# All engine loops written out, and the causal attention's weighted sum in four column tiles with values stationary

### Which function is being tuned?

```python
x = x + _L0_xattn_ref(_layernorm(x), ctx, ctx)      # 8 heads, no mask
x = x + _L0_ffn_ref(_layernorm(x), w_up, w_down)    # ternary weights, Hadamard transforms
x = x + _L1_xattn_ref(_layernorm(x), ctx, ctx)      # the causal attention:
x = x + _L1_ffn_ref(...)

# x: (64, 128, 512); in _L1_xattn_ref, 16 heads of 32:
scores = jnp.einsum('bhqd,bhkd->bhqk', qh, kh) / math.sqrt(hd)
scores = jnp.where(causal[None, None], scores, -10000.0)
attn = jax.nn.softmax(scores, axis=-1)
out = jnp.einsum('bhqk,bhkd->bhqd', attn, vh)
```

### What was edited?

Every hardware loop becomes a Python loop, so all steps are written out with constants in the place of registers. In the causal attention the product of a head now holds the values (128x32) as stationary operand and streams the transposed exponentials (128 columns); the four heads of a part go to the four column tiles and give the result with channels on partitions. When a batch is whole, ScalarE copies it to `oT` in the midst of the last part's exponentials (`turn_out`), TensorE turns it back with four transposes into the same bank, and VectorE reads it there as before.

```diff
@@ -86,15 +86,9 @@
         return self.turn * 3 + (self.k + ahead) // 2
 
 
-def run_steps(eng, first, loop_from, loop_to, last, body):
-
-    assert (loop_to - loop_from) % 6 == 0
-    for k in range(first, loop_from):
-        body(Step(0, k))
-    with eng.Fori(0, (loop_to - loop_from) // 6) as turn:
-        for k in range(6):
-            body(Step(turn, loop_from + k))
-    for k in range(loop_to, last + 1):
+def run_steps(eng, first, last, body):
+
+    for k in range(first, last + 1):
         body(Step(0, k))
 
 
@@ -290,7 +284,7 @@
                             sp.dma_start(Q[i][n * D:(n + 1) * D, :, :], q_split[:, i, part, :]).then_inc(Q_loaded[i], 16)
                     for n, part in enumerate((0, 1, 0, 1, 2, 0)):
                         sp.dma_start(K[i][n * D:(n + 1) * D, :, :], k_split[:, i, part, :]).then_inc(K_loaded[i], 16)
-            run_steps(sp, -8, 2, 116, 126, step)
+            run_steps(sp, -8, 126, step)
             for b in range(FIRST):
                 sp.wait_ge(ffn.recip_done, b + 1)
                 sp.dma_start(ffn.recips[b], ffn.recip[:, b, :]).then_inc(ffn.recips_stored[b], 16)
...
@@ -584,14 +578,7 @@
 
 def pipeline(eng, n, depth, body, lead=8, ahead=0):
 
-    assert n % 8 == 0 and depth <= lead + 1
-    turns = (n - ahead - lead) // 8
-    for k in range(lead):
-        body(At(0, k, n))
-    with eng.Fori(0, turns) as turn:
-        for k in range(lead, lead + 8):
-            body(At(turn, k, n))
-    for k in range(lead + 8 * turns, n + depth):
+    for k in range(n + depth):
         body(At(0, k, n))
 
 
@@ -1038,6 +1025,7 @@
         masked = sb("masked", [128, 4, H], F32)
         total, recip = sb("total", [128, 4, H], F32), sb("recip", [128, 4, H], F32)
         PT = [sb(f"PT{i}", [128, H, 128], F32) for i in range(2)]
+        oT = sb("oT", [128, 2, CK, 128], F32)
         masked_v, o_sum, o_norm = sb("masked_v", [128, C], F32), sb("o_sum", [128, 2, C], F32), sb("o_norm", [128, C], F32)
         x3 = sb("x3", [128, 2, C], F32)
         identf, identb = sb("identf", [128, 128], F32), sb("identb", [128, 128], BF16)
@@ -1047,7 +1035,7 @@
 
         s_ps = ps("s_ps", [128, 2, 2, 512], F32)
         pT_ps = [ps(f"pT_ps{i}", [128, G, 128], F32) for i in range(2)]
-        bank_a, bank_b = ps("bank_a", [128, CK, 128], F32), ps("bank_b", [128, C], F32)
+        bank_a, bank_b = ps("bank_a", [128, CK, 128], F32), ps("bank_b", [128, CK, 128], F32)
 
         const_in, const_ready, far_turned = sem("const_in"), sem("const_ready"), sem("far_turned")
...
@@ -1086,7 +1074,7 @@
                                      ctxT[b].rearrange("(c r) k -> r c k", r=128)[h * D:(h + 1) * D]).then_inc(k_loaded[i], 16)
                 if t.exists(1):
                     b, i = t.batch(1), t.slot(1, 4)
-                    at_least(held, o_filled, b - 3)
+                    at_least(held, oT_filled, b - 3)
                     sp.dma_start(V[i][:, :], ctx[b]).then_inc(v_loaded[i], 16)
                 if t.exists(4):
                     b, i = t.batch(4), t.slot(4, 2)
@@ -1193,7 +1181,7 @@
                         dve.wait_ge(o_filled, b + 1)
                         dve.wait_ge(masked_v_done, b + 1)
                         at_least(dve, o_norm_done, b - 1)
-                        dve.tensor_tensor(o_sum[:, i, :], bank_b[:, :], masked_v[:, :], ALU.add).then_inc(o_sum_done, 1)
+                        dve.tensor_tensor(o_sum[:, i, :], bank_b[:, :, :].rearrange("p c d -> p (c d)"), masked_v[:, :], ALU.add).then_inc(o_sum_done, 1)
                     if t.exists(3) and c % 2 == 0:
                         b, i = t.batch(3), t.slot(3, 2)
                         dve.wait_ge(pT_filled, b * CK + c + 1)
@@ -1283,6 +1271,13 @@
                         last.then_inc(pT_filled, 1)
                         if c > 0:
                             products(t, 3, c - 1)
+                    if t.exists(4) and c == 0:
+
+                        b, i = t.batch(4), t.slot(4, 2)
+                        pe.wait_ge(oT_done, b + 1)
+                        for k in range(CK):
+                            last = pe.transpose(bank_b[:, k, :], oT[:, i, k, :], identf[:, :])
+                        last.then_inc(o_filled, 1)
                     if t.exists(3) and c == 0:
 
                         b = t.batch(3)
@@ -1305,10 +1300,10 @@
                 pe.wait_ge((pT_even_done, pT_odd_done)[c % 2], b * 2 + c // 2 + 1)
                 for g in range(G):
                     h = c * G + g
-                    last = pe.matmul(bank_b[:, h * D:(h + 1) * D], PT[i][:, h, :], V[t.slot(back, 4)][:, h * D:(h + 1) * D],
+                    last = pe.matmul(bank_b[g * D:(g + 1) * D, c, :], V[t.slot(back, 4)][:, h * D:(h + 1) * D], PT[i][:, h, :],
                                      start=True, stop=True)
                 if c == CK - 1:
-                    last.then_inc(o_filled, 1)
+                    last.then_inc(oT_filled, 1)
             pipeline(pe, B, 5, step)
 
         @block.scalar
@@ -1333,6 +1328,8 @@
                             at_least(act, pT_filled, (b - 1) * CK)
                             at_least(act, total_done, b - 3)
                         for g in range(G):
+                            if g == 2 and c == CK - 1 and t.exists(3):
+                                turn_out(t)
                             h = c * G + g
                             act.activation(P[:, i, h, :], s_ps[:, c % 2, g // 2, g % 2 * 128:g % 2 * 128 + 128], ACT.Exp, scale=SCALE, bias=bias[:, i, h:h + 1],
                                            accum_out=sums[:, t.slot(2, 4), h:h + 1]).then_inc(exp_done, 1)
@@ -1340,6 +1337,15 @@
 
                             at_least(act, masked_v_done, b - 3)
                             act.activation(masked[:, t.slot(2, 4), :], bias[:, i, :], ACT.Exp, bias=cols[:, 1:2]).then_inc(masked_done, 1)
+                if t.exists(3) and not t.exists(2):
+                    turn_out(t)
+
+            def turn_out(t):
+
+                b, i = t.batch(3), t.slot(3, 2)
+                act.wait_ge(oT_filled, b + 1)
+                at_least(act, o_filled, b - 1)
+                act.activation(oT[:, i], bank_b[:, :, :], ACT.Copy).then_inc(oT_done, 1)
             pipeline(act, B, 5, step)
 
 
@@ -1375,12 +1381,7 @@
 
 def units(eng, body):
 
-    for k in range(2):
-        body(Unit(0, k, 0), Unit(0, k, 1), Unit(0, k, -1))
-    with eng.Fori(0, 3) as q:
-        for k in range(2, 6):
-            body(Unit(q, k, 0), Unit(q, k, 1), Unit(q, k, -1))
-    for k in range(14, 17):
+    for k in range(Unit.UNITS + 1):
         body(Unit(0, k, 0), Unit(0, k, 1), Unit(0, k, -1))
 
 
@@ -1513,7 +1514,7 @@
                     for b in range(4):
                         load_first(b)
                     for b in range(NB):
-                        if not isinstance(u.q, int):
+                        if u.eight() < 6:
 
                             held.wait_ge(y_done, u.n() * NB + (b + 1))
                             sp.dma_start(X[i][:, b, :], x[(u.eight() + 2) * NB + b]).then_inc(x_loaded[i][b // 4], 16)
```

More of the change, by code:

```diff
@@ L374, in step @@
                                        ALU.mult, ALU.add).then_inc(v_done, 1)
-            run_steps(pool, -6, 4, 118, 126, step)
+            run_steps(pool, -6, 126, step)
             pool.memset(w_half[:, :], 0.5).then_inc(preset, 1)
@@ L439, in step @@
                     dve.reciprocal(ffn.recip[:, b, :], ffn.sums[:, b, :]).then_inc(ffn.recip_done, 1)
-            run_steps(dve, -7, 1, 115, 125, step)
+            run_steps(dve, -7, 125, step)
             dve.wait_ge(w_total_filled, 1)
@@ L522, in step @@
                         last.then_inc(pv_done, 1)
-            run_steps(pe, -2, 2, 122, 128, step)
+            run_steps(pe, -2, 128, step)
         @block.scalar
@@ L559, in _ @@
                 act.dma_start(Q[0][n * D:(n + 1) * D, :, :], q_split[:, 0, part, :]).then_inc(Q_loaded[0], 16)
-            run_steps(act, -1, 4, 124, 129, step)
+            run_steps(act, -1, 129, step)
 class At:
@@ L1060, in causal_attention @@
             sem, ("qT_filled", "qT_done", "s_filled", "max_done", "bias_done", "exp_done", "masked_done"))
-        pT_filled, pT_even_done, pT_odd_done, o_filled, mv_filled, shift_done = map(
-            sem, ("pT_filled", "pT_even_done", "pT_odd_done", "o_filled", "mv_filled", "shift_done"))
+        pT_filled, pT_even_done, pT_odd_done, oT_filled, oT_done, o_filled, mv_filled = map(
+            sem, ("pT_filled", "pT_even_done", "pT_odd_done", "oT_filled", "oT_done", "o_filled", "mv_filled"))
         total_done, recip_done, masked_v_done, o_sum_done, o_norm_done, x3_done = map(
```

### What did one profiled run look like?

The page is one execution under the profiler, slowest core; times in us unless marked ns, Lnnn a source line. Parts: engine busy times, 40 slices in busy tenths (PEclk is TensorE's granted clock), DMA queues, the critical chain, the costliest instruction groups (busy, mean ns, idle before and its releaser), DMA issues. The chain is left out here.

```text
span 3829.6 us, 86995 instructions
## 1 busy us (share of the span) xinstructions
PE 3609.2 (94%) x24901; PEld 1966.3 (51%) x24963; DVE 2830.3 (74%) x4445; ACT 2527.7 (66%) x6353; POOL 1738.6 (45%) x2148
## 2 busy tenths in 40 slices
PE   6999999999999999699999979999998999999997
PEld 1222222222222222387777857777776666556664
DVE  7888888888888889587777757777775555464645
ACT  3777777777777777577667747777764554545454
POOL 5444444444444442466666625545453233342524
PEclk9999999999999999899999989999998999999998
DMA  7777777777777776333333323333451022120402
GB/s 131 122 121 121 123 123 122 123 122 123 124 123 122 123 123 138 116 112 107 109 102 110 100 65 104 106 100 108 143 164 57 1 70 65 48 86 8 128 1 78
DMA packets 344162, 389.93 MB, mean 102 GB/s; under 512 B 58640, under 2 KB 223120, under 8 KB 343952
## 3 DMA queue, kind: packets, MB, share of 16 engines
q1 hardware_dynamic: 316464, 352.03, 41.8%
q10 hardware_dynamic: 27488, 35.41, 3.7%
HBM read 200.65 MB, written 84.93 MB: 75 GB/s over the span
## 5 line engine op out<-in xcount | busy, mean ns | idle before, releaser
L535 ACT ACTIVATE a_P<-a_ring_ps 128x512 f32<-128x512 f32 x2048 | 1085.3, 604 | 386.1 <-PE a_ring_ps L483 383.0
L391 DVE TENSOR_REDUCE a_neg_max<-a_max_ps 128x2 f32<-128x1024 f32 x1024 | 1200.3, 1219 | 170.8 <-PE a_max_ps L503 147.9
L503 PE MATMUL a_max_ps<-a_K,a_Q 96*128 96x512 bf16 x2048 | 621.7, 385 | 32.9 <-DMA a_Q<-a_q_split 24.9
L483 PE MATMUL a_ring_ps<-a_Q,a_K 98*128 98x512 bf16 x2048 | 618.2, 383 | 4.2 <-DMA a_Q<-a_max_rows 2.1
L520 PE MATMUL a_pv_ps<-a_P,a_V 128*32 128x512 f32 x4096 | 545.8, 605 | 1.8 <-ACT a_out_sb L540 1.8
L483 PEld LDWEIGHTS a_ring_ps<-a_Q,a_K 98*128 98x128 bf16 x2048 | 157.0, 96 | 657.8 <-ACT a_P L535 585.1
L1337 ACT ACTIVATE c_P<-c_s_ps,c_bias 128x128 f32<-128x128 f32 x1024 | 363.4, 377 | 52.3 <-DVE c_bias L1182 46.4
L330 POOL TENSOR_SCALAR a_var_eps<-a_mean_var 128x1 f32<-128x1 f32 x64 | 12.2, 190 | 645.3 <-DVE a_mean_var L407 645.2
L503 PEld LDWEIGHTS a_max_ps<-a_K,a_Q 96*128 96x128 bf16 x2048 | 182.4, 98 | 213.9 <-DVE a_neg_max L391 46.4
L1177 DVE TENSOR_REDUCE c_neg_max<-c_s_ps 128x4 f32<-128x512 f32 x256 | 176.7, 690 | 135.0 <-PE c_s_ps L1272 134.4
L1308 PE MATMUL c_bank_b<-c_V,c_PT 128*128 128x32 f32 x2048 | 253.1, 268 | 2.8 <-DVE c_PT L1200 2.8
(11 more groups left out here) (268 smaller groups left out, 7053.2 us busy)
## 6 DMA issues: line engine op xcount, KB each, us to landing
a_K<-a_k_split SPq DMA_DIRECT2D x384, 128.0 KB, 7.1
a_Q<-a_q_split SPq DMA_DIRECT2D x378, 128.0 KB, 4.6
heads_out<-a_out_sb ACTq DMA_DIRECT2D x128, 256.0 KB, 4.6
w_first_in<-in_x_dram SPq DMA_DIRECT2D x112, 256.0 KB, 3.5
w_second_in<-in_ctx_dram SPq DMA_DIRECT2D x64, 256.0 KB, 4.1
w_third_in<-in_ctxT_dram SPq DMA_DIRECT2D x64, 256.0 KB, 4.1
x<-b_x SPq DMA_DIRECT2D x64, 256.0 KB, 2.0
c_x_in<-x SPq DMA_DIRECT2D x64, 256.0 KB, 3.5
```

What stands on the lines that cost most here:

```text
L391: dve.tensor_reduce(neg_max[:, p, 2 * u:2 * u + 2], max_ps[u % 2][:, :, :], AX.X, ALU.max, negate=True).then_inc(max_taken, 1)
L483: pe.matmul(ring(s, use_of(k))[:, :], K[i][:, h, n:n + 128], Q[i][:, h, :], start=True, stop=True).then_inc(scores_filled, 1)
L503: last = pe.matmul(max_ps[u % 2][:, j, :], Q[i][0:KROW, h, m:m + 128], K[i][0:KROW, h, :], start=True, stop=True)
L535: act.activation(P[p][k // NT][:, k % NT, :], ring(s, use_of(k))[:, :], ACT.Exp, scale=SCALE).then_inc(exp_done, 1)
```

### How long did it take before?

| | |
|---|---|
| time, median of 3 (lowest to highest) | 3835.23 us (3833.32 to 3836.39) |
| profiled execution: its time, its span | 3831.43 us, 3829.6 us |
| busy in the span: PE, PEld, DVE, ACT, POOL | 3609.2, 1966.3, 2830.3, 2527.7, 1738.6 us |
| instructions in the span | 86995 |
| causal attention's weighted sum (L1308), first to last start | 2271.9 to 2927.4 us |
| PE busy in 100 to 1300 us (first stage) | 1187.92 of 1200 us |
| PE busy in 3000 to 3200 us (last stage) | 189.61 of 200 us |
| fetches of instructions, both queues | 210 packets, 2.48 MB, 0.3% of the DMA engines' time |

### Did it help?

Change in run time: -1.7%.

The changed kernel takes 3766.29 us (median of four, 3760.96 to 3779.81) against 3835.81 us (3833.32 to 3842.69): ratio 0.9827, 95% interval 0.9809 to 0.9845, 69.5 us less. The profiled execution was the slowest of the four, 3779.81 us.

The account below looks back on a forecast made before the run. The prediction took TensorE to bound the causal attention at 10.2 us a batch, ScalarE next at 9.6 us. Taking 38 us (product) and 2 us (loops) from the time before gave about 3795 us, between 3755 and 3826.

Parts of the forecast that it names:

- 38 us from the new product: Causal attention: the new weighted sum saves 0.6 us a batch over 64 batches, 38 us less.
- Loops are worth 2 us, since TensorE is as full inside them as outside: All loops: writing them out gives little, an estimated 2 us, chiefly in the last stage.
- The last stage has gaps, and a little of the loops' gain lies there: Last stage: TensorE has gaps there, so most of the loops' estimated 2 us falls there.
- Late instruction fetches could slow the first stage: First stage: late fetches, with split exponentials, cause some 20 us of stalls against 5 gained, 3850 us; chance of slower 0.08.
- A pass with the values stationary costs 45 to 60 ns: Causal attention's weighted sum: a 128-column pass in column tiles costs 45 to 60 ns, some 1.7 us a batch.
- The four transposes cost 0.66 us a batch as said: Causal attention: turning the result back adds four TensorE transposes of 158 ns, 0.6 us a batch.
- 0.4 was said: Causal attention: TensorE waits about 0.4 us, as products, copy, transposes back, addition and next scores follow one another.
- The first quarter of a step gains nothing, and ScalarE sets 9.6 us: Causal attention: no gain in the first quarter of a batch, and ScalarE sets 9.6 us a batch.
- the 0.6 us forecast: Causal attention: the saving expected per batch, 0.6 us, multiplied by 64 batches.

### Why the total was right and its terms were wrong

The prediction gave 3795 us (3755 to 3826), faster, with 38 us from the new product and 2 us from the loops. Measured were 3766 us, 69.5 us less than before. The direction was right. That the total fell within the range is luck, as both terms missed, in opposite ways. **The main cause of the gain is the writing out of the loops:** that alone, with the old weighted sum, gave 56 us (3834.6 to 3778.6 us), and the second stage alone 49 us (to 3785.2 us). The new product adds 12 us.

- *Loops are worth 2 us, since TensorE is as full inside them as outside.* Wrong, and the step that failed is where it was read: in windows of the causal attention, where TensorE was at 40 of 40 us and could not show what a loop costs. In the second stage it was at 186 of 200 us. Two costs are found there, of about the same size. One is paid at the jump back: VectorE stands 3 us at the head of its loop body for nothing that the profile names, that step lasts 12.5 to 14.6 us, and a jump costs 4.2 us in all, 21 us for five. At three of the five TensorE's granted clock also fell to 0.5 for 3.4 us behind the idle time, by my estimate 3 x 1.7 = 5 of the 21 us. The other is paid in every looped step: 9.60 us away from the jumps, where a written-out step takes 9.15, so 21 us for 48 steps. Where one operation waits for the one ahead of it on the same engine, the engine idles 0.26 us looped and 0.04 us written out (VectorE's `b_v` behind `b_amax`); that such waits make up the 0.44 us a step is likely and not isolated. With 3 turns of 16 steps in the place of 6 turns of 8, two jumps back were left for five and 24 of the 49 us were gone (3808.9 us), while looped steps away from the jumps still took 9.56 us.
- What a jump back waits for was not isolated. Packets of an instruction queue come bunched at these jumps, and singly, one some halfway, between them. The Trainium skill, page "Runtime: NRT & Kernel Launch", section "Instruction fetch mechanics", states that a taken branch to code outside the window held on the chip "forces a DMA fetch of the target page before execution can continue". The bunches and the 3 us fit it; that the fetch itself is the stall, and which engine's fetch is the first, no run here isolates. A fetch at a jump need not cost time: in the kernel before, the causal attention's loop fetched nothing from 2400 to 2800 us, and with only the second stage written out the same loop fetched 26 packets on one queue there. The longest wait for nothing that the profile names was 0.8 us in that stretch, and the step took 10.19 us both times, with TensorE full.
- *The last stage has gaps, and a little of the loops' gain lies there.* Right in place, wrong in size: it took 890 to 895 us looped and 871 to 873 us written out.
- *Late instruction fetches could slow the first stage.* It was told as the way to the other side, and the slower stage is there: with the first stage's loops put back the changed kernel took 3750.0 us, 16 us less. In the kernel before, that stage fetched no instruction from 160 us on to about 1500 us; written out it fetches 108 packets there, and a group of heads takes 12.00 us for 11.85. No large group of instructions was longer. TensorE was idle 25 us of 1200 for 12, as its weight loads waited 46 times for the small transfer of row maxima into `Q` (44.8 us), which they did not do there with the stage looped. Why that transfer comes late, and whether the fetches delay it, stays open. The sum should have had the loss as a term.
- *A pass with the values stationary costs 45 to 60 ns.* Right: 67.3 / 1264 = 53 ns, from 122 ns. The four transposes cost 0.66 us a batch as said. The first weight load of them waits 0.37 us for ScalarE's copy, where 0.4 was said, though TensorE's matmuls pause only 0.13 us of it (5.3 us in 40 steps).
- *The first quarter of a step gains nothing, and ScalarE sets 9.6 us.* Too good: 10.08 us. Between the first scores of consecutive parts, in one step each:

| part, us | 0 | 1 | 2 | 3 | step |
|---|---|---|---|---|---|
| before | 3.10 | 2.21 | 2.67 | 2.21 | 10.19 |
| changed | 3.54 | 1.75 | 2.81 | 1.98 | 10.08 |
| row maxima in PSUM | 3.55 | 1.75 | 2.34 | 2.24 | 9.88 |
| turning back left out | 2.76 | 1.90 | 2.34 | 2.24 | 9.24 |

The first part became 0.44 us longer, where "no gain" was said: products, ScalarE's copy, transposes and VectorE's sum stand in a row. Without the copy and the transposes a step takes 9.24 us and the kernel 3724.1 us, so turning the result back costs 0.84 us a step. The third part lost what the column tiles gave it, because VectorE's bias operation, 0.23 us alone, lasts 1.17 us: it ends together with GpSimd's addition of 512 elements (1.27 us), ScalarE starts its exponentials 0.9 us late, and the scores of the fourth part wait for them. With the maxima read from PSUM every such operation took 0.22 us and the kernel 3750.5 us; the third part gained 0.47 us and the fourth gave 0.26 of it back. The forecast had looked at TensorE and ScalarE and not at who shares what with VectorE. The old sum had the same wait without harm, as TensorE was the limit: with all loops written out and the old sum, 66 bias operations lasted over 0.4 us, the median of them 1.33 us, and the step was 10.23 us against 10.19. The Trainium skill, page "SBUF — State Buffer", section "Who interferes with whom", says that VectorE's `tensor_scalar` can take the port pair shared with GpSimd, and that whoever issues first holds the pair for the whole instruction while the other fully blocks. The trace agrees: the bias operation, begun 0.12 us behind GpSimd's, ended with it, 1.17 us for 0.23.

Even without the turning back and with the maxima in PSUM the step stays at 9.25 us. Without the turning back ScalarE still waits 0.5 to 0.7 us for transposes twice a step. The exchange of exponentials and scores through two buffers would explain it, but that is argued, not tried.

### What carries over to other kernels?

Read the cost of a loop in each stage by itself, and not in a stage where TensorE is full. At the jumps back look for "issue" idle at the head of the body and for bunched instruction packets; away from them compare short waits between dependent operations of one engine. A longer body takes away only the first of these two costs. Writing out is no gain by itself: in a stage whose looped body fetches nothing it cost time here. When a tuned engine gets faster, lay the next step out part by part for all engines before taking its saving times the number of steps: here 0.11 us of the 0.6 us forecast arrived, or 0.15 against the old sum in straight code too.

### What did the runs show of the hardware?

- A jump back in a hardware loop cost 4.2 us with 8 steps a turn and 3.1 us with 16, with VectorE idle 3 us; a looped step cost 0.4 us more than a written-out one (9.60 for 9.15 us). In the causal attention, where TensorE is full, loops cost nothing that the step shows (10.19 us looped, 10.23 written out).
- The first stage's bodies ran from about 160 to 1500 us without one packet on the instruction queues; the second stage's fetched again at every jump back.
- Code written out is not free: in the stage that keeps the DMA engines 72% busy it cost 1.3% (12.00 for 11.85 us a group).
- A VectorE operation on 4 elements a partition lasted up to 1.31 us beside GpSimd, for 0.23 alone; read from PSUM, it always took 0.22 us (256 times).
- A float32 pass of 128 columns, in four column tiles with 32 stationary columns, costs TensorE 53 ns, less than half of a pass of 32 columns under a stationary load of 128, 122 ns.
